# Attention score of a recurrent kernel: TensorE score passes replaced by a transposing row sum on VectorE

## The edit

The second layer's result is no longer split. ScalarE multiplies it by the sign of W3 (`sign_2`, float32 to SBUF) where it made the `hi` copy, and VectorE sums over units (`sum_2`) where it made the `lo` part. The transposing reduction adds within each quarter of 32 partitions, so two small DMAs lift one quarter of each half to the other's partitions, VectorE adds the two (`total_of`, 32 columns), and ScalarE takes the sigmoid of 32 columns. Two DMAs store them; the broadcast stays. `scores` and its waits are gone from TensorE. `score` has three buffers where it had one, and `late_scores`, which used `x32` and `h32` at the end, is gone. A pair's bank is now released by `a2_ready` (ScalarE) where it was by `a2lo_ready` (VectorE).

```diff
-        score = sb("score", [P, NC, CH])
+        score = sb("score", [P, HIST // NC, NC, CH])
...
# SyncE
+            def lift_partials(done):
+                sp.wait_ge(part_ready, done)
+                for k in range(2):
+                    sp.dma_start(part_up[k * H:k * H + Q, :, :], part[k * H + Q:(k + 1) * H, :, :]).then_inc(part_landed, 16)
+
+            def spread_scores(group, buffer):
+                if not isinstance(group, int) or group > 0:
+                    sp.wait_ge(score_landed, 16 * group)
+                sp.wait_ge(s_ready, NC * group + NC)
+                rows = score_rows.rearrange("(g k) (b j) -> k b g j", k=2, b=Q)
+                for k in range(2):
+                    sp.dma_start(rows[k], s_col[k * H:k * H + Q, :, :]).then_inc(rows_stored, 16)
+                if not isinstance(group, int) or group >= HIST // NC:
+                    sp.wait_ge(gus_ready, NC * group - HIST + NC)
+                sp.wait_ge(rows_stored, 32 * group + 32)
+                sp.dma_start(score[:, buffer, :, :], score_rows.partition_broadcast(P)).then_inc(score_landed, 16)
...
# ScalarE
-                a.activation(a2_hi[:, p, :], ps[:, B_PAIR[p], :], ACT.Copy).then_inc(a2hi_ready[p], NC)
+                a.activation(a2[:, p, :], ps[:, B_PAIR[p], :], ACT.Identity, scale=w3_col[:, 2:3]).then_inc(a2_ready[p], NC)
...
-                a.activation(s_rows[:, :], ps[:, bank, :], ACT.Sigmoid,
-                             bias=p_att[:, PACK_ATT["b3"]]).then_inc(s_ready, NC)
+                a.activation(s_col[:, :, :], total[:, :, :], ACT.Sigmoid, bias=p_att[:, PACK_ATT["b3"]]).then_inc(s_ready, NC)
...
# VectorE
-                v.tensor_tensor(a2_lo[:, p, :], ps[:, B_PAIR[p], :], a2_hi[:, p, :], ALU.subtract).then_inc(a2lo_ready[p], NC)
+                v.tensor_reduce(part[:, p, :], a2[:, p, :].rearrange("p (b j) -> p j b", b=Q), AX.X, ALU.add,
+                                apply_transpose=True).then_inc(part_ready, NC // 2)
+
+            def total_of(count):
+                dve.wait_ge(part_landed, 8 * count)
...
+                v.tensor_tensor(total[:, :, :], part[:, :, :], part_up[:, :, :], ALU.add).then_inc(total_ready, NC)
...
# TensorE
-                for part in (a2_hi, a2_lo):
-                    for p in range(2):
-                        done = m.matmul(ps[p * H:(p + 1) * H, bank, :], w3_pair[:, :], part[:, p, :],
-                                        start=part is a2_hi, stop=part is a2_lo)
...
-                    if score_of(low - 1):
-                        pe.wait_ge(s_ready, scored(s0 + (off - 1)))
...
-                        pe.wait_ge(a2lo_ready[0], paired(s0 + (off - 1)))
+                        pe.wait_ge(a2_ready[0], paired(s0 + (off - 1)))
```

More of the change, by code:

```diff
@@ L26 @@
 ACT = mybir.ActivationFunctionType
+AX = mybir.AxisListType
 F32 = mybir.dt.float32
@@ L34 @@
 NC = 4
+Q = 32
 LEAKY = 0.0003
@@ L41 @@
 B_XH, B_A1, B_HH, B_R, B_A2, B_GHH, B_Z, B_GXH = range(8)
-B_SCORE, B_GR, B_GU = B_R, B_R, B_Z
+B_GR, B_GU = B_R, B_Z
 B_PAIR = (B_XH, B_A2)
@@ L90, in rec_kernel @@
     TILED = 5
-    SCORED = TILED + NC
-    FIRST_SCORED = SCORED - 1
+    FOLDED = TILED + 3
     EARLY = LAG + NC
@@ L96, in rec_kernel @@
     SPLIT_X, SPLIT_G = LAG - 3, LAG + 1
-    assert (LOOP_HI - LOOP_LO) % HIST == 0
+    STEP_LO, STEP_HI = 6, 6 + (T - 6) // 3 * 3
+    assert (LOOP_HI - LOOP_LO) % HIST == 0 and HIST == 3 * NC
     def has(item):
@@ L107, in paired, with folds_of, folded @@
         return n - (TILED - NC)
[L109 to L118, removed]
+    def folds_of(low):
+        return low % NC == FOLDED % NC and has(low - FOLDED)
+    def folded(n):
+        return n - (FOLDED - NC)
     def gxh_bank(item):
@@ L124, in att_bank @@
         return B_GXH if isinstance(item, int) and item < 2 * NC and item % 2 == 0 else B_A1
-    LAST_SCORED = ITEMS - NC + SCORED - 2
     with ExitStack() as ctx:
@@ L143, in rec_kernel @@
         w3_col = sb("w3_col", [P, 4])
-        w3_pair = sb("w3_pair", [P, H], F16)
         b_att2 = sb("b_att2", [P, 1])
@@ L176, in rec_kernel @@
         a1_lo = sb("a1_lo", [P, NC, CH], F16)
-        a2_hi = sb("a2_hi", [P, 2, CH], F16)
-        a2_lo = sb("a2_lo", [P, 2, CH], F16)
-        s_rows = sb("s_rows", [P, CH])
+        a2 = sb("a2", [P, 2, CH])
+        part = sb("part", [P, 2, CH // Q])
+        part_up = sb("part_up", [P, 2, CH // Q])
+        total = sb("total", [P, 2, CH // Q])
+        s_col = sb("s_col", [P, 2, CH // Q])
         score_rows = nc.dram_tensor("score_rows", (NC, CH), F32, kind="Internal").ap()
@@ L184, in rec_kernel @@
         gus = sb("gus", [P, 2, CH])
-        late_scores = x32, h32
         news_hi, news_lo = x_hi, x_lo
@@ L223, in rec_kernel @@
         a2_pe, a2p_ready = [sem(f"a2_pe{p}") for p in range(2)], [sem(f"a2p_ready{p}") for p in range(2)]
-        a2hi_ready, a2lo_ready = [sem(f"a2hi_ready{p}") for p in range(2)], [sem(f"a2lo_ready{p}") for p in range(2)]
-        score_pe, s_ready = sem("score_pe"), sem("s_ready")
+        a2_ready, part_ready = [sem(f"a2_ready{p}") for p in range(2)], sem("part_ready")
+        part_landed, total_ready, s_ready = sem("part_landed"), sem("total_ready"), sem("s_ready")
         rows_stored, score_landed = sem("rows_stored"), sem("score_landed")
@@ L266, in load_step, with scores_between @@
                 load_x(step, c).then_inc(x_landed[c], 16)
[L268 to L275, removed]
+            def lift_partials(done):
[13 more added lines that the diff above has]
+                sp.dma_start(score[:, buffer, :, :], score_rows.partition_broadcast(P)).then_inc(score_landed, 16)
+            def scores_between(step, c, buffer):
+                known = isinstance(step, int)
+                if c == 0 and (not known or step >= 3):
+                    spread_scores(step - 3, buffer)
+                if c == 2 and (not known or step >= 2):
+                    lift_partials(NC * step - NC)
             sp.wait_ge(z_pe, 1)
@@ L284, in _, with whole_step @@
             sp.dma_start(p_rest[:, :], pack_rest).then_inc(rest_landed, 16)
[L285 to L291, removed]
+            def whole_step(step, buffer):
                 for c in range(NC):
                     load_step(step, c)
[L294 to L308, removed]
+                    scores_between(step, c, buffer)
+            for step in range(2, STEP_LO):
+                whole_step(step, step % 3)
+            with sp.Fori(STEP_LO, STEP_HI, 3) as step:
+                for k in range(3):
+                    whole_step(step + k, k)
+            for step in range(STEP_HI, T):
+                whole_step(step, step % 3)
+            for step in range(T, T + 3):
+                scores_between(step, 0, step % 3)
+                if step < T + 2:
+                    scores_between(step, 2, None)
             sp.wait_ge(y_ready, 1)
@@ L318, in _ @@
             g.memset(g32[:, :, :], 0.0).then_inc(zeroed, 1)
+            g.memset(part_up[:, :, :], 0.0).then_inc(zeroed, 1)
             def state_news(item, count):
@@ L361, in early @@
                 if has(low - LAG - 1):
-                    gated_share(low - LAG - 1, low - LAG, 4 * NC)
+                    gated_share(low - LAG - 1, low - LAG, 16)
                 if has(low - 1):
@@ L366, in early, with gated_share @@
                     state_news_low(low - 1, low)
-            def gated_share(item, count, landed, rows=score):
+            def gated_share(item, count, landed):
                 pool.wait_ge(gu_ready, count)
                 pool.wait_ge(score_landed, landed)
-                g.tensor_tensor(gus[:, item % 2, :], gu[:, item % 2, :], rows[:, item % NC, :], ALU.mult).then_inc(gus_ready, 1)
+                g.tensor_tensor(gus[:, item % 2, :], gu[:, item % 2, :], score[:, item % HIST // NC, item % NC, :], ALU.mult).then_inc(gus_ready, 1)
             pool.wait_ge(xlo_ready, LOW_DVE)
@@ L394, in slot @@
                 if has(low - LAG - 1):
-                    c, k = (low - LAG - 1) % NC, (low - LAG - 1) % 2
+                    c, k, w = (low - LAG - 1) % NC, (low - LAG - 1) % 2, (low - LAG - 1) % HIST // NC
                     pool.wait_ge(gu_ready, at(LAG + 1))
                     pool.wait_ge(score_landed, landed(LAG + 1))
-                    g.tensor_tensor(gus[:, k, :], gu[:, k, :], score[:, c, :], ALU.mult).then_inc(gus_ready, 1)
+                    g.tensor_tensor(gus[:, k, :], gu[:, k, :], score[:, w, c, :], ALU.mult).then_inc(gus_ready, 1)
                 if has(low - 1):
@@ L431, in late @@
                     pool.wait_ge(ge_ready, item - 2)
-                gated_share(item - 1, item, 16 * ((item - 1) // NC + 1), score if item <= ITEMS - 2 * NC else late_scores[(item - 1) // NC - T + 2])
+                gated_share(item - 1, item, 16 * ((item - 1) // NC + 1))
                 if low == ITEMS:
@@ L550, in relu_2, with sign_2, scores_of @@
                              scale=w3_col[:, 3:4]).then_inc(a2p_ready[p], NC)
-            def high_2(p, count):
```

(111 more changed lines are left out.)

## What the kernel has to compute

```python
hist, news = inputs[:, :-1, :], inputs[:, -1, :]          # 2048 x 50 x 128 and 2048 x 128
hs = gru(hist)                                            # 50 steps, 128 units
emb = concat([hs, news - hs, news, hs * news])
a = relu(emb @ att_W1 + att_b1)                           # 128 units
a = relu(a @ att_W2 + att_b2)                             # 64 units
ats = sigmoid(a @ att_W3 + att_b3)                        # one score per row and step
# second recurrence over the same 50 steps, h starts at 0
u = sigmoid(hs_t @ Wu + bu + h @ Uu)
r = sigmoid(hs_t @ Wr + br + h @ Ur)
c = tanh(hs_t @ Wc + bc + r * (h @ Uc))
u_ = ats_t * u
h = (1 - u_) * h + u_ * c
# then batch norm of [h, news] and a small dense head with a sigmoid
```

## Baseline

| what | value |
|---|---|
| median of 3 runs (lowest to highest) | 1932.87 us (1932.86 to 1934.15) |
| span of the profiled execution | 1930.2 us |
| PE busy, share of the span | 1914.1 us, 99% |
| POOL busy | 1639.8 us, 85% |
| DVE busy | 1501.7 us, 78% |
| ACT busy | 1458.1 us, 76% |
| granted TensorE clock | 1.00 in 500:960 and in 960:1420 us |
| one step of four items (starts of `attention_2` in the chain: 964.89, 1002.88 us) | 37.99 us |
| issue to landing of the last two `score_rows` broadcasts | 4.2 us each |

### Its profile

The page is one execution under the profiler, slowest core; times in us unless marked ns, Lnnn a source line. Parts: engine busy times, 40 slices in busy tenths (PEclk is TensorE's granted clock), DMA queues, the critical chain, the costliest instruction groups (busy, mean ns, idle before and its releaser), DMA issues.

```text
span 1930.2 us, 46212 instructions
## 1 busy us (share of the span) xinstructions
PE 1914.1 (99%) x17555; PEld 998.4 (52%) x17555; DVE 1501.7 (78%) x2349; ACT 1458.1 (76%) x2470; POOL 1639.8 (85%) x1395
## 2 busy tenths in 40 slices
PE   8999999999999999999999999999999999999998
PEld 4455555555555555555555555555555555555554
DVE  7887777777777777777777777777777777777787
ACT  7877777777777777777777777777777777777775
POOL 7788888888888888888888888888888888888874
PEclk9999999999999999999999999999999999999999
DMA  3121111112111211121121112111211211121110
GB/s 126 55 72 51 50 61 61 50 50 72 52 54 50 72 50 50 53 69 50 50 72 50 53 53 71 51 50 50 72 50 50 70 52 50 53 70 54 40 45 23
DMA packets 37854, 110.20 MB, mean 57 GB/s; under 512 B 4348, under 2 KB 4732, under 8 KB 31304
## 3 DMA queue, kind: packets, MB, share of 16 engines
q1 hardware_dynamic: 37560, 107.57, 17.4%
q10 hardware_dynamic: 144, 0.26, 0.1%
HBM read 107.39 MB, written 0.42 MB: 56 GB/s over the span
## 4 chain that ended last, share of the span: by engine, by line
PE 93%; ACT 2%; DVE 2%; POOL 1%; issue 1%; DMA 0%; SPq 0%; DVEq 0%; ACTq 0%; POOLq 0%
PE ps L1128 87%; PE ps L1211 3%; PE ps L1129 1%; PE ps L1202 1%; POOL hn L326 0%; POOL x_lo L345 0%; ACT x_hi L501 0%; ACT ps L549 0%; ACT a_hi L486 0%; DMA x<-in_xs 0%; DVE ps L828 0%; PE ps L1414 0%; ACT ps L594 0%; PE ps L1415 0%; DVE ps L810 0%
## 5 line engine op out<-in xcount | busy, mean ns | idle before, releaser
L1128 PE MATMUL ps<-h_hi,w_hi 128*64 128x512 f16 x1384 | 524.9, 379 | 6.0 <-DVE a_lo L816 1.5
L1129 PE MATMUL ps<-h_hi,w_hi 128*64 128x512 f16 x1384 | 524.9, 379 | 0.0
L1129 PE MATMUL ps<-h_lo,w_hi 128*64 128x512 f16 x1384 | 524.5, 379 | 0.0
L1129 PE MATMUL ps<-h_hi,w_lo 128*64 128x512 f16 x1384 | 524.5, 379 | 0.0
L1128 PE MATMUL ps<-h_lo,w_hi 128*64 128x512 f16 x1384 | 524.5, 379 | 0.0
L1128 PE MATMUL ps<-h_hi,w_lo 128*64 128x512 f16 x1384 | 524.5, 379 | 0.0
L332 POOL TENSOR_TENSOR hn_lo<-hn,hn_hi 128x512 f16<-128x512 f32 x200 | 232.6, 1163 | 159.8 <-ACT hn_hi L481 159.7
L326 POOL TENSOR_TENSOR hn<-h,news 128x512 f32<-128x512 f32 x200 | 256.1, 1281 | 77.5 <-DVE h L1001 77.5
L627 ACT ACTIVATE ps<-gt,p_rest 128x512 f32<-128x512 f32 x185 | 127.7, 690 | 201.8 <-DVE gt L998 201.8
L345 POOL TENSOR_TENSOR x_lo<-x,x_hi 128x512 f16<-128x512 f32 x196 | 227.5, 1161 | 17.7 <-ACT x_hi L501 13.5
L405 POOL TENSOR_TENSOR d<-h,hc 128x512 f32<-128x512 f32 x186 | 237.6, 1278 | 0.0
(11 more groups left out here) (171 smaller groups left out, 6817.6 us busy)
## 6 DMA issues: line engine op xcount, KB each, us to landing
x<-in_xs SPq DMA_DIRECT2D x199, 256.0 KB, 3.0
score<-score_rows SPq DMA_DIRECT2D x48, 1024.0 KB, 4.7
news<-in_xs SPq DMA_DIRECT2D x4, 256.0 KB, 5.1
x<-score_rows SPq DMA_DIRECT2D x1, 1024.0 KB, 4.2
h<-score_rows SPq DMA_DIRECT2D x1, 1024.0 KB, 4.2
score_rows<-s_rows SPq DMA_DIRECT2D x50, 8.0 KB
p_rest<-in_pack_rest SPq DMA_DIRECT2D x1, 776.0 KB, 7.8
p_att<-in_pack_att SPq DMA_DIRECT2D x1, 290.0 KB, 4.8
```

The costliest lines, as they stand in the source:

```text
L1128: m.matmul(ps[0:H, bank, :], weights[:, 0:H], moving, start=start, stop=stop)
L1129: return m.matmul(ps[H:P, bank, :], weights[:, H:P], moving, start=start, stop=stop)
```

## Expected

TensorE was taken to bound the kernel, busy in all 460 us of a 460 us window. 1932.9 - 21.3 for the score matmuls + 0.5 lost at start and end = 1912.1 us, range 1909.5 to 1917.0.

## On the chip

Change in run time: -0.93%.

The changed kernel takes 1914.68 us (median of 4 runs, 1914.58 to 1916.02) against 1932.86 us before: 18.2 us less, a ratio of 0.9907 with a 95% interval of 0.9895 to 0.9919. Its profiled execution has a span of 1912.9 us against 1930.2. The forecast was 1912.1 us, so 20.8 us of gain were expected and 2.6 us of them are missing. The spans differ by 17.3 us and the medians by 18.2, as the profiled execution of the kernel before was one of its shorter ones.

What follows compares the result with a forecast made beforehand.

Steps and rivals of the forecast that it cites:

- the prediction's main step: TensorE, each step: a pair of score matmuls holds it 0.213 us, so removal saves 0.43 us of 37.99 us.
- That all 50 passes are paid in full: TensorE, whole kernel: all 100 pairs of score matmuls removed at 0.213 us each, 21.3 us gained, nothing taking their place.
- No idle time in front of the score matmuls: TensorE: no idle time stands before the score matmuls, so their 21.3 us are paid in full.
- That start and end lose 0.5 us: Start and end of the kernel: an allowance of 0.5 us lost there, added to the forecast time.
- The last broadcast of the scores: Kernel end: 8.3 us spare before GpSimd's first use; extra DMAs and later sigmoid take perhaps 4 us of that.
- The mis-sized term: VectorE's reduction of 512 columns: about 0.7 us, as the `lo` subtraction reading as many took 0.69 us.
- That VectorE has room: VectorE, each step: it keeps about 29.5 us of work in a step of 37.56 us.
- The signed copy: ScalarE's copy with the sign of W3: about 0.1 us more than the 0.60 us copy.
- the earlier release of the bank: Loop: XH's bank is released one instruction earlier, so no new TensorE wait is likely.

Runs made afterwards that it cites:

- the shorter reduction: Changed kernel with the transposing reduction reading its 512 columns in order, summing 32 neighbouring columns instead of every sixteenth: 1915.25 us in a single run.

## Review

### Why the prediction was nearly met, and what it had wrong

The gain is the TensorE time of the score matmuls in the loop. With nothing but these matmuls taken out of the kernel before (one of 32 columns left in their place as a signal), the kernel took 1913.94 us against 1932.67, nearly the same as the whole change, 1914.68. Between the last TensorE wait of the start and the first of the end, the changed kernel needs 1736.10 us against 1755.88: 19.78 us for 46 score passes (a pass is the four score matmuls of one step), or 0.43 us each. That is two pairs of matmuls at 0.215 us a pair, where the prediction had 0.213. This was the prediction's main step, and it held in the loop. The time came out 2.6 us above the forecast, and in spans 3.5 us of the gain are missing, for the reasons below.

Point by point:

- That all 50 passes are paid in full, 21.3 us, was the step that failed. Two passes lie in the first 105 us and two in the last 70, where other engines set the pace. With the matmuls alone taken out, the start from the last wait ahead of the first pass took 67.03 us against 67.05, and the end 69.7 us as before, where 1.7 us had been counted on. TensorE's waits in the start grew by 0.8 us together. No idle time in front of the score matmuls was taken as proof that they bound the kernel, but in those parts TensorE stands idle somewhat later, and that wait takes back what is saved.
- That start and end lose 0.5 us was too little. The change itself lengthened the start by 1.8 us over the bare removal (68.82 against 67.03 us, from TensorE's wait near 37 us on) and the end by 1.1 us (70.8 against 69.7). The start's loss is two small additions of partial sums which took 1.25 us each instead of 0.18. Both stood where GpSimd was at work on operands in SBUF (the one at 52.55 us ended at 53.80, as GpSimd's product of 52.16 to 53.75 us did; the other ended at 80.42 and GpSimd's product at 80.38), and TensorE waited 1.33 and 1.18 us for the reset gate's product behind them. With the two additions moved to where GpSimd is idle they took 0.18 us, the same stretch of the start 67.01 us and the kernel 1912.62 us, so the place decides and not the first execution. That GpSimd is the cause is read from the overlap and not shown by a run: both slow additions also stood right behind the same other VectorE instruction, which they do not in the new place. The Trainium skill, SBUF — State Buffer, section "Who interferes with whom", says that a VectorE instruction with two SBUF inputs contends with a GpSimd instruction that reads SBUF. By that rule, the trace agrees: both inputs of the addition lie in SBUF, and in the loop, where it stands right before GpSimd's next start, it takes 0.18 us.
- The longer end is by one trace mostly a matter of order on ScalarE: it waited 0.62 us for VectorE's addition before the last sigmoid, and `gu`, `gr` and what GpSimd does with the head's weights came behind it. With the sigmoid placed last in that slot, the stretch fell from 70.8 to 70.1 us in the trace, but the times, 1912.60 against 1912.62 us, do not resolve it; the other 0.4 us stay open. The last broadcast of the scores, which the prediction looked at, was not what did it: it was expected to lose perhaps 4 of its 8.3 us to spare, and kept 4.3.
The mis-sized term did not reach the loop: with the shorter reduction the stretch between TensorE's two waits took 1736.11 us against 1736.10. Start and end were shorter by 0.6 us together in that one trace.
- That VectorE has room was right for the loop of this change but was argued from an average. It is idle for about 7 us of a step, yet with each reduction made twice, 2.1 us more, the kernel took 1944.07 us, 29.4 us more than the changed kernel, and the step 38.05 us instead of 37.56. The room left in the one slot where the reductions stand is, as an estimate from these figures, about 1.6 us (2.1 added, 0.5 shown).
- The signed copy costs 0.09 us more than the plain one, as forecast, and the earlier release of the bank and the threefold score buffer bring nothing that the runs show: in the loop the whole change gained what 46 passes are worth and no more.

The sum as it came out, in spans: -19.8 us in the middle, -0.4 in the first 37 us (where no score pass stands, so not a gain of the change that any run shows), +1.8 in the rest of the start, +1.1 at the end, -17.3 in all.

### What to carry to other kernels

Work taken off the engine that bounds the loop is paid in the loop and only there: count how many of its instances lie in the fill and the drain, and price those at nothing until a wait of that engine says otherwise. What moves to other engines is judged slot by slot, against what is free in the slot where it stands and not against the engine's idle time of a whole step. A tiny instruction need not stay tiny: an addition with two SBUF inputs took 1.25 us beside a GpSimd instruction and 0.18 us where GpSimd waits. Where a trace shows such a case, try it in the other place, and try to put a step that nobody needs soon behind those that TensorE waits for.

### What the runs showed of the hardware that was not expected

- A VectorE reduction of 512 float32 columns took 1.06 us at a stride of 64 bytes and 0.71 us in order; transposing blocks on the way cost 0.03 us.
- The addition of two 128x32 tiles took 0.18 us where GpSimd was idle and 1.25 us beside GpSimd's reads.
- A single matmul of 32 columns, recorded with 179 ns, took back only about 0.03 us per step when it stood in place of two full pairs: the middle stretch was 1.4 us longer than in the changed kernel, which has neither, over 46 steps.
